# Moved cells stored in the row order of the weight tiles and loaded over 128 partitions

## The edit

The DRAM buffers that held the staged cells are replaced by `d_row1`, `d_flip1`, `d_row2` and `d_flip2` in the row order of `v1`, `flip1`, `v2` and `flip2`, and by `d_square` for the squares of the corner fields; each is read by one transfer over 128 partitions, `d_extra` by a sixth. The near cells are stored by eight transfers, issued when all eight near pieces have been copied, in place of sixteen; rows of `d_flip1` that hold nothing are filled with zeros by two more. The first 64 rows of the pair tile are ordered by quartet, and the narrow tile holds the squares of fields 0 and 3 of each quartet, with one tile `moved_e` in place of two. The stores of `d_extra` come between the two halves of the across stores, and the loads of the narrow tile come first. A memset of `flip1` is gone.

```diff
-        stages = [in_t1[:, s, :] for s in range(14)] + [in_t2[:, s, :] for s in range(4)]
+        stages = [in_t1[:, s, :] for s in range(PIECES)] + [in_te[:, 4 + s, :] for s in range(EXTRA_ROUNDS)]
+        stages += [in_t1[:, PIECES + s, :] for s in range(4)] + [in_t2[:, s, :] for s in range(4)]
         stages += [in_te[:, s, :] for s in range(4)] + [in_gram[:, s, :] for s in range(4)]
 
...
-        d_low = nc.dram_tensor("d_low", (QUARTETS, 2, FOUR, FIELDS, J), F32, kind="Internal").ap()
-        d_high = nc.dram_tensor("d_high", (2, QUARTETS, FOUR, FIELDS, J), F32, kind="Internal").ap()
-        d_far = nc.dram_tensor("d_far", (BLOCKS, FOUR, FOUR, FIELDS, J), F32, kind="Internal").ap()
-        d_far_flip = nc.dram_tensor("d_far_flip", (BLOCKS, FIELDS, FOUR, FOUR, J), F32, kind="Internal").ap()
-        d_across = nc.dram_tensor("d_across", (HALVES, EIGHT, EIGHT, HALF, J), F32, kind="Internal").ap()
-        d_across_flip = nc.dram_tensor("d_across_flip", (HALVES, HALF, EIGHT, EIGHT, J), F32, kind="Internal").ap()
+        d_row1 = nc.dram_tensor("d_row1", (P, FIELDS, J), F32, kind="Internal").ap()
+        d_flip1 = nc.dram_tensor("d_flip1", (FIELDS, P, J), F32, kind="Internal").ap()
+        d_row2 = nc.dram_tensor("d_row2", (P, HALF, J), F32, kind="Internal").ap()
+        d_flip2 = nc.dram_tensor("d_flip2", (HALF, P, J), F32, kind="Internal").ap()
+        d_square = nc.dram_tensor("d_square", (2, QUARTETS, FIELDS, J), F32, kind="Internal").ap()
         d_extra = nc.dram_tensor("d_extra", (EXTRA, FIELDS, J), F32, kind="Internal").ap()
...
-            def store_near(k):
-                i = NEAR + k
-                sp.wait_ge(staged_copied, i + 1)
-                for of, part in ((d_low[k], 0), (d_high[:, k], 1)):
-                    sp.dma_start(of.rearrange("w v h j -> (v h) w j"), stage(i)[:, 2 * part:2 * part + 2, :])\
-                        .then_inc(near_stored, 16)
+            near_rows = d_row1[0:64, :, :].rearrange("(n r) h j -> n (r h) j", n=QUARTETS)
+            near_flips = d_flip1[:, 0:64, :].rearrange("h (n r) j -> h n (r j)", n=QUARTETS)
+
+            def near_stage(v, w, width=1):
+                cells = t1[v * FIELDS:P, 0:2 * QUARTETS, :].rearrange("p (n a) b -> p n (a b)", n=QUARTETS)
+                return cells[:, :, w * J:(w + width) * J]
+
+            def clear_flips():
+                sp.wait_ge(xb_cleared, 1)
+                zeros = xb[0][0:FIELDS, 1:3, :, :].rearrange("p b g f -> p (b g f)").rearrange("p (n j) -> p n j", j=J)
+                for r in (3, 6):
+                    sp.dma_start(near_flips[:, :, r * J:(r + 1) * J], zeros).then_inc(flips_cleared, 16)
+
+            def store_near_rows():
+                sp.wait_ge(staged_copied, EXTRA_AT)
+                for w, v, r in ((0, 1, 0), (1, 1, 3), (2, 2, 6)):
+                    count = (FOUR - v) * FIELDS
+                    target = near_rows[:, r * FIELDS:r * FIELDS + count, :].rearrange("n p j -> p n j")
+                    sp.dma_start(target, near_stage(v, w)).then_inc(row1_stored, 16)
+
+            def store_near_flips():
+                for v, w, r in ((0, 1, 0), (1, 2, 4), (2, 3, 7)):
+                    count = FOUR - w
+                    sp.dma_start(near_flips[:, :, r * J:(r + count) * J],
+                                 near_stage(v, w, count)[0:FIELDS, :, :]).then_inc(flip1_stored, 16)
+
+            def store_squares():
+                for c, v in enumerate((0, 3)):
+                    sp.dma_start(d_square[c].rearrange("n h j -> h n j"), near_stage(v, v)[0:FIELDS, :, :])\
+                        .then_inc(square_stored, 16)
 
...
             def store_far(k):
                 i = FAR + k
                 q, upper = divmod(k, 2)
+                rows = slice(64 + q * 16, 80 + q * 16)
                 sp.wait_ge(staged_copied, i + 1)
                 if upper:
-                    target = d_far_flip[q].rearrange("h v w j -> (h v) w j")
+                    target = d_flip1[:, rows, :].rearrange("h (v w) j -> h v (w j)", v=FOUR)
+                    sp.dma_start(target, stages[i]).then_inc(flip1_stored, 16)
                 else:
-                    target = d_far[q].rearrange("w v h j -> (v h) w j")
-                sp.dma_start(target, stage(i)).then_inc(far_stored, 16)
+                    target = d_row1[rows, :, :].rearrange("(w v) h j -> (v h) w j", w=FOUR)
+                    sp.dma_start(target, stage(i)).then_inc(row1_stored, 16)
 
             def store_across(n):
                 i = ACROSS + n
                 k = ACROSS_ORDER[n]
                 half, upper, part = k // 4, k // 2 % 2, slice(k % 2 * FOUR, (k % 2 + 1) * FOUR)
+                rows = slice(half * 64, (half + 1) * 64)
                 sp.wait_ge(staged_copied, i + 1)
                 if upper:
-                    target = d_across_flip[half, :, :, part, :].rearrange("h v w j -> (h v) w j")
+                    target = d_flip2[:, rows, :].rearrange("h (v w) j -> h v w j", v=EIGHT)[:, :, part, :]
+                    sp.dma_start(target.rearrange("h v w j -> h v (w j)"), stages[i]).then_inc(flip2_stored, 16)
                 else:
-                    target = d_across[half, part, :, :, :].rearrange("w v h j -> (v h) w j")
-                sp.dma_start(target, stage(i)).then_inc(across_flip_stored if upper else across_stored, 16)
-
-            def rows_of(of, row, step, count, width=1):
-                return bass.AP(of.tensor, of.offset + row * HJ, [[step * HJ, count], [1, width * HJ]])
-
-            def load_near():
-                sp.wait_ge(near_stored, 16 * NEAR_STORES)
-                near = (d_low, 0, 8), (d_low, 5, 8), (d_high, 2, 4), (d_high, 35, 4)
-                for i, (of, row, step) in enumerate(near):
-                    sp.dma_start(v1[i * 8:(i + 1) * 8, :, :].rearrange("p h j -> p (h j)"),
-                                 rows_of(of, row, step, QUARTETS)).then_inc(moved1_loaded, 16)
-                for m in range(2):
-                    sp.dma_start(v1[32 + m * 16:48 + m * 16, :, :].rearrange("p h j -> p (h j)"),
-                                 rows_of(d_low, 2 + m, FOUR, 2 * QUARTETS)).then_inc(moved1_loaded, 16)
-                sp.dma_start(flip1[32:64, :, :].rearrange("p h j -> p (h j)"),
-                             rows_of(d_high, 0, FOUR, 2 * QUARTETS, 2)).then_inc(moved1_loaded, 16)
-                extra = ((d_low, 1, 8), (d_high, 3, 4)), ((d_low, 4, 8), (d_high, 34, 4))
-                for m in range(2):
-                    for c, (of, row, step) in enumerate(extra[m]):
-                        sp.dma_start(moved_e[m][c * 64:(c + 1) * 64, :, :].rearrange("p h j -> p (h j)"),
-                                     rows_of(of, row, step, QUARTETS)).then_inc(ve_loaded, 16)
+                    target = d_row2[rows, :, :].rearrange("(w v) h j -> w v h j", v=EIGHT)[part, :, :, :]
+                    sp.dma_start(target.rearrange("w v h j -> (v h) w j"), stage(i)).then_inc(row2_stored, 16)
 
             def load_extra():
                 sp.wait_ge(extra_stored, 16 * EXTRA_STORES)
+                sp.wait_ge(square_stored, 16 * 2)
                 sp.dma_start(ve[:, :, :].rearrange("p h j -> p (h j)"),
                              d_extra.rearrange("e (s k) j -> (e s) (k j)", s=SLOT_GROUPS)).then_inc(ve_loaded, 16)
-
-            def load_far():
-                sp.wait_ge(far_stored, 16 * FAR_STORES)
-                sp.dma_start(v1[64:128, :, :].rearrange("p h j -> p (h j)"),
-                             d_far.rearrange("q w v h j -> (q w v) (h j)")).then_inc(moved1_loaded, 16)
-                for q in range(BLOCKS):
-                    sp.dma_start(flip1[64 + q * 16:80 + q * 16, :, :],
-                                 d_far_flip[q].rearrange("h v w j -> (v w) h j")).then_inc(moved1_loaded, 16)
-
-            def load_across():
-                sp.wait_ge(across_stored, 16 * ACROSS_STORES)
-                sp.dma_start(v2[:, :, :].rearrange("p h j -> p (h j)"),
-                             d_across.rearrange("n w v h j -> (n w v) (h j)")).then_inc(moved2_loaded, 16)
-
-            def load_across_flip():
-                sp.wait_ge(across_flip_stored, 16 * ACROSS_STORES)
-                for n in range(HALVES):
-                    sp.dma_start(flip2[n * 64:(n + 1) * 64, :, :],
-                                 d_across_flip[n].rearrange("h v w j -> (v w) h j")).then_inc(moved2_loaded, 16)
+                sp.dma_start(moved_e[:, :, :].rearrange("p h j -> p (h j)"),
+                             d_square.rearrange("c n (s k) j -> (c n s) (k j)", s=SLOT_GROUPS)).then_inc(ve_loaded, 16)
+
+            def load_rows1():
+                sp.wait_ge(row1_stored, 16 * ROW1_STORES)
+                sp.dma_start(v1[:, :, :].rearrange("p h j -> p (h j)"), d_row1.rearrange("r h j -> r (h j)"))\
+                    .then_inc(moved1_loaded, 16)
+
+            def load_flips1():
+                sp.wait_ge(flip1_stored, 16 * FLIP1_STORES)
```

(110 more changed lines are left out.)

## The program it belongs to

```python
# inputs (512, 32, 32), W0 (1024, 128), W1 (4096, 128), all float32
x = inputs; res = []
for W in (W0, W1):
    prev = x.shape[1]
    z = einsum('bhd,bmd->bhmd', inputs, x).reshape(b, 32 * prev, 32)
    x = einsum('bpd,pj->bjd', z, W)
    res.append(x)
out = sum(concatenate(res, axis=1), axis=-1)      # (512, 256)
```

## Where the time went without the edit

| quantity | value |
|---|---|
| time, median of 3 | 196.39 us (193.19 to 197.3) |
| profiled execution | 196.78 us, span 195.0 us |
| busy PE / DVE / ACT / POOL | 83% / 37% / 29% / 18% |
| mean granted TensorE clock | 0.921 |
| DMA packets, bytes | 20047, 27.48 MB |
| chain of waits: PE / DMA | 63% / 24% |
| `DMA ve<-d_extra` in the chain | 16% |
| `d_te<-te` issue to landing | 9.8 us |
| `gram<-d_te` issue to landing | 5.9 us |

### Its profile

The page is one execution under the profiler, slowest core; times in us unless marked ns, Lnnn a source line. Parts: engine busy times, 40 slices in busy tenths (PEclk is TensorE's granted clock), DMA queues, the critical chain, the costliest instruction groups (busy, mean ns, idle before and its releaser), DMA issues.

```text
span 195.0 us, 3218 instructions
## 1 busy us (share of the span) xinstructions
PE 161.0 (83%) x1372; PEld 125.6 (64%) x1372; DVE 71.8 (37%) x123; ACT 55.7 (29%) x93; POOL 35.1 (18%) x60
## 2 busy tenths in 40 slices
PE   7999999981004809895939999999989899999993
PEld 5534459981004709781313888889989898888882
DVE  0928405700006059600199990001849490000000
ACT  2466673742000402650000000003746556100001
POOL 8972000515002000605100000000053500000000
PEclk9999999999555766997978999999999999999999
DMA  5999699996999994999998530000130300865301
GB/s 195 377 302 326 198 321 310 169 91 71 144 241 152 115 85 64 117 99 183 242 229 289 190 136 0 3 0 0 57 108 23 93 0 3 165 153 183 150 0 54
DMA packets 20047, 27.48 MB, mean 141 GB/s; under 512 B 1888, under 2 KB 14688, under 8 KB 19552
## 3 DMA queue, kind: packets, MB, share of 16 engines
q1 hardware_dynamic: 18368, 23.07, 54.9%
q0 software_dynamic: 1664, 4.20, 9.1%
HBM read 17.04 MB, written 10.22 MB: 140 GB/s over the span
## 4 chain that ended last, share of the span: by engine, by line
PE 63%; DMA 24%; SPq 5%; DVE 3%; issue 2%; POOL 1%; ACT 1%; DVEq 0%; POOLq 0%
DMA ve<-d_extra 16%; PE acc_ps L636 14%; PE t_ps L601 10%; DMA xb<-x_dims 8%; PE acc_ps L640 7%; PE t_ps L611 4%; PE te_ps L625 4%; PE acc_ps L650 4%; PE t_ps L561 3%; PE t_ps L569 3%; PE acc_ps L537 2%; PE t_ps L544 2%; SPq L206 2%; PE t_ps L582 2%; PE acc_ps L647 2%
## 5 line engine op out<-in xcount | busy, mean ns | idle before, releaser
L601 PE MATMUL t_ps<-xb,z 128*128 128x128 f32 x256 | 35.8, 298 | 22.2 <-issue 16.2
L601 PEld LDWEIGHTS t_ps<-xb,z 128*128 128x128 f32 x256 | 33.0, 208 | 25.4 <-issue 18.8
L473 ACT ACTIVATE t<-t_ps 128x512 f32<-128x512 f32 x32 | 19.0, 597 | 81.8 <-PE t_ps L601 81.8
L393 DVE TENSOR_TENSOR z<-x 128x256 f32<-128x256 f32 x16 | 10.0, 623 | 76.2 <-DMA xb<-x_dims 45.1
L636 PE MATMUL acc_ps<-t,v 128*128 128x256 f32 x128 | 28.2, 381 | 0.0
L636 PEld LDWEIGHTS acc_ps<-t,v 128*128 128x128 f32 x128 | 24.2, 190 | 4.2 <-issue 1.0
L310 POOL DMA_DIRECT2D x<-x_dims x8 | 4.7, 584 | 98.6 <-PE te_ps L625 98.6
L407 DVE TENSOR_TENSOR z<-x 128x1024 f32<-128x1024 f32 x16 | 19.5, 1216 | 0.0
L613 PE MATMUL t_ps<-xb,z 128*64 128x64 f32 x256 | 19.0, 230 | 0.0
L611 PE MATMUL t_ps<-xb,z 128*64 128x64 f32 x256 | 19.0, 230 | 0.0
L625 PE MATMUL te_ps<-xb,xe 128*48 128x128 f32 x256 | 16.8, 273 | 2.1 <-issue 1.5
(11 more groups left out here) (70 smaller groups left out, 145.1 us busy)
## 6 DMA issues: line engine op xcount, KB each, us to landing
d_te<-te SPq DMA_DIRECT2D x4, 768.0 KB, 9.8
w_sb<-w SPq DMA_DIRECT2D x8, 256.0 KB, 5.2
x<-x_dims POOLq DMA_DIRECT2D x8, 256.0 KB, 6.9
xb<-x_dims POOLq DMA_DIRECT2D x32, 64.0 KB, 6.8
gram<-d_te SPq DMA_DIRECT2D x2, 1024.0 KB, 5.9
d_low<-t SPq DMA_DIRECT2D x8, 128.0 KB, 4.1
d_high<-t SPq DMA_DIRECT2D x8, 128.0 KB, 4.0
d_far<-t SPq DMA_DIRECT2D x4, 256.0 KB, 3.2
```

What stands on the lines that cost most here:

```text
L393: dve.tensor_tensor(z1[r][:, :, 0:32].rearrange("p g (i n) -> p i g n", i=4), four, four, ALU.mult)\
L473: act.activation(t1[:, :, at:at + QUAD_B], t1_ps[quad % 3][:, :].rearrange("p (b h) -> p h b", h=FIELDS), ACT.Copy).then_inc(t1_copied, 1)
L601: last = pe.matmul(t1_ps[quad % 3][:, i * P:(i + 1) * P], z1[r][:, g, :], xb[u % 2][:, :, first + g, :], start=True, stop=True)
```

## On the chip

Change in run time: -9.7%.

The changed kernel takes 175.74 us (median of 4 runs, 174.37 to 176.13) against 195.97 us: ratio 0.903, 95% interval 0.890 to 0.916, 20.2 us less. Every version has some slower executions; times here are medians of all of them, while ratios compare the fast ones alone, by which the gain is 18.9 us. The forecast was 188.0, between 180.0 and 199.0. The profiled execution has a span of 174.3 us, against 195.0.

What follows compares the result with a forecast made beforehand. DMA traffic and its waits were taken to bound the stretch before the first output pass. Loads from near 37 us, pass near 80, narrow tile's matmuls near 119 instead of 127.75: about 8 us off, 188.0 us, between 180.0 and 199.0.

Steps and rivals of the forecast that it cites:

- Direction: Whole kernel: faster by over 2% given chance 0.65, within 2% 0.18, slower 0.17.
- VectorE's stop at the narrow tile: Before the first output pass: VectorE's wait for `ve` until 70.4 us should vanish with the narrow tile's loads issued first.
- The rates: Loads before the first pass: narrow tile 3 us, v1 12, flip1 20 at 100 GB/s, x loads 7, v2 and flip2 about 18.
- the stall that was to hold the first pass until 119 us: In the first pass: `te` stored near 97, landing some 10 later, read back in 6; narrow tile's matmuls near 119, before 127.75.
- Added small packets: Rival, near half of `flip1`: 2,048 added packets at 158 ns cost 20 us of the engines, 203 us total; slower had 0.17.
- Contiguous rows gain.: Near loads: contiguous transfers over 128 partitions beat strided ones over 8 or 16; 1.13 MB took 56% of engines, against 0.82 MB 88%.
- Start of the first pass: First output pass: can start near 80 us, with loads starting near 37, 3 us later than before.
- the sum: Loads before the first pass, from near 37 us: narrow tile 3, v1 12, flip1 20, x loads 7, giving a start near 80.

## Afterwards

### Why the prediction was wrong

The forecast was 188.0 us, between 180.0 and 199.0; the kernel took 175.7, against 196.0 before. The main cause of the 20.2 us is how the loads into SBUF are cut: a transfer over all 128 rows moves its bytes much faster than the same bytes in transfers over 8, 16 or 64 rows. From 46 to 66 us the memory traffic ran at 328 GB/s in place of 157. With the loads of v1, flip1 and flip2 cut up again the changed kernel took 187.4 us instead of 175.7 (11.6 of the 20.2), and with the loads of the narrow tile put behind v1 in addition 194.9 (7.5 more), as slow as the kernel before. So the order of the loads has a share, as long as the transfers are slow.

- *Direction, and that VectorE's stop at the narrow tile would vanish.* Right. The 31.18 us from issue to landing of that load left the chain, 8.0 us of them an idle VectorE, and the last x load in the chain ahead of the pass is now that of unit 2, landed at 55.2, where it was that of unit 4, landed at 96.5. But order alone, tried in the kernel before, gave only 4 us (191.6): without fast transfers the x loads took 18 to 21 us to land and became the wait.
- *The rates, the step that failed.* The forecast had the loads drain slowly, with 20 us for flip1 (2 MB at 100 GB/s), 18 for v2 and flip2, and the store of `te` near 97 us, "about as before". flip1 landed 9.2 us behind v1, and flip2 6.1 us behind flip1. The forecast took 100 GB/s as what 512-byte pieces cost; it was what transfers over few rows cost. In the kernel before, the far flips joined to 64 rows and the across flips to 128 gave 184.5 us, and the same layout with the old cut gave 195.5. The store of `te` went out at 76.1, and not even then because of the loads: its queue was free at 66.0 and it waited for TensorE. So the stall that was to hold the first pass until 119 us did not occur: the pass ran through and reached the narrow tile's matmuls at 107.0. Those 12 us are the whole miss.
- *Added small packets.* The strongest case for the other side was 2,048 more 512-byte packets at 158 ns of an engine each, 20 us, 203 us in all. Packets fell from 20,047 to 16,814, mainly because a transfer over 128 rows put four 512-byte pieces into each 2048-byte packet. Nor would more of them have cost that: with the flips loaded in transfers of 16 and 64 rows there were 21,502 packets and 177.1 us. The 158 ns were misread, too: they are the mean over all packets of that queue from 60 to 70 us, some of 2 and 16 KB among them, while the 512-byte ones took 0.05 to 0.12 us. What a 512-byte packet takes goes with the rows of its transfer: 0.045 to 0.049 us in a piece of 64 rows and 0.08 to 0.09 in pieces of 16, both behind full-width loads. Slow transfers ahead add to that (0.12 us in pieces of 16 in the kernel before), but the 64 rows joined there still had 0.05 to 0.09.
- *"Contiguous rows gain."* Right in effect, wrong in reason. v1 landed 11.7 us after its issue (12 were forecast), but not because its rows lie side by side: in transfers of 8 rows the kernel took 180.7 us with neighbouring rows and no longer (178.5 us) with rows 128 KB apart. What counts is the number of rows.
- *Start of the first pass.* Forecast near 80, measured 86.1, and that it came so close is luck. The forecast added up transfers: 42 us from the first load until the narrow tile, v1, flip1 and the x loads were in. They were in after 22 (41.3 to 63.4; of the x loads, those of units 2 and 3), and the pass did not wait for them. What it waited for was TensorE: the x load of unit 2 landed at 55.2, four steps lasted until 75.45, and the natural products, which the sum left out, took 10.65 us more. The loads went out at 41.3 rather than 37, because the last staged piece was copied at 32.05 (29.16 before) and 9.2 us of store issues stood behind it, 4.6 of them for the extra cells (4.4 in all before). The same stores free their tile only at 39.9, so the x load of unit 2 goes out at 43.0, where it was 36.5.

The cut's effect on the time isn't a sum of parts: in the changed kernel the flips cut into pieces of 16 and 64 rows cost 1.3 us alone, v1 cut into eights 5.0, both 11.6. Its effect on the transfers is: from the first load to the landing of the last flips the changed kernel needed 28.2 us, and the cuts added 13.9, 15.2 and, both together, 29.4. Most of the 13.9 and about half of the 15.2 did not reach the first pass, which began 1.6 and 7.1 us later behind the first load, and with both cuts 12.2. The traces fit the reading that the changed kernel has room there: its queue was free 10 us before TensorE let it store `te`. With both cuts the x load of unit 4 landed only at 85.2 (12.61 us in the chain) and held the pass back. No run varied that room alone. Why a packet takes longer in a transfer over few rows isn't shown either; the traces don't tell the packets by engine.

The Trainium skill, page "SBUF — State Buffer", section "Door 1: The DMA port swizzle", says that the rate of a transfer follows the number of DMA ports that its partitions reach, and gives 104 GB/s for partitions 0 to 15 and 328 GB/s for 128, for single transfers of 1 MiB. The traces agree in size: 118 GB/s in the stretch with 16-row pieces, 328 GB/s over the full tiles; that the second figure is the same is chance, since that stretch mixes several transfers on two queues. The Trainium skill, page "DMA: Bandwidth & Descriptors", section "Why a DMA increments its semaphore by 16 and not by 1", has the number of engines as the largest one up to 16 that divides the slowest dimension on both sides. For a transfer of 8 rows that makes 8 engines; no run here shows the engines one by one.

### What to carry to other kernels

When a stretch is DMA-bound at a rate far under what other stretches of the same trace reach, look first at how many partitions each transfer in flight writes, and only then at packet sizes or at distances in DRAM. Slow transfers over few rows also slow what shares the engines with them, here the x loads, so a packet's time read among them is no price for another cut. A long piece in the chain of waits isn't worth its length: with the narrow tile's 31 us taken out by order alone, the next wait took their place and 4 us were gained. Once the engine behind the transfers sets the pace, later landings cost little (1.3 us for 13.9), until they reach the next load that it needs. And before pricing a stall behind a wait, add up the work of the engine that waits: the ten microseconds of natural products were on the path in any case.

### What the runs showed of the hardware

- A 16384-byte load packet took 0.61 us in a transfer over 128 partitions, 1.42 us in the stretch with 8-row transfers, and 2.3 to 3.6 us among the kernel before's near loads. The SyncE queue's packets there took 88% of the time of 16 engines at 91 GB/s in all (40 to 50 us), and 84% at 328 GB/s in the changed kernel (46 to 66 us). A busy share near 100% doesn't mean that bytes flow at full rate.
- Loads of 512-byte pieces over 128 partitions appear as 2048-byte packets, over 64 or 16 partitions as 512-byte packets. Behind full-width loads a 64-row flip piece took 0.045 to 0.049 us a packet and 16-row pieces 0.08 to 0.09, which per byte is some 1.6 and 3 times the 2048-byte packet at 0.116 us.
- Rows of 16 KB that lay 128 KB apart in DRAM loaded no slower than contiguous ones, in transfers of 8 rows (1.28 against 1.42 us a packet).
